# A DLRM kernel on one core: the tower's three steps are spread over three chunks, and the first couple of chunks is contracted before the loop

## The chip, the cores and the metric

One core of a Trainium2 chip. The metric is the device time of one execution in microseconds; the time of a kernel is the median of its runs.

## The reference

512 samples, each with 32 embedding rows of 32 numbers, gathered from 32 tables by `ids`. Two layers of a compressed interaction network follow, and their outputs are only needed summed over the embedding's 32 dimensions. Then 16 context numbers are appended, and a tower of three layers ends in one number for each sample:

```python
e = stack([tbl_f[ids[:, f]] for f in range(32)], axis=1)      # 512 x 32 x 32
x = e
for W in (W0, W1):                                            # 1024x128, 4096x128
    z = einsum('bhd,bmd->bhmd', e, x).reshape(b, -1, 32)
    x = einsum('bpd,pj->bjd', z, W); res.append(x)
z = sum(concatenate(res, axis=1), axis=-1)                    # 512 x 256
h = maximum(concatenate([z, dense_ctx], 1) @ W_top1 + b_top1, 0)   # 272 x 512
h = maximum(h @ W_top2 + b_top2, 0)                                # 512 x 256
y = h @ W_top3                                                     # 256 x 1
```

## The kernel before, in words

The weights W0 and W1 are first contracted with each other into `v_near`, `v_far` and `v_square`, so that for each sample only third-order sums of its embedding rows are needed: sums over the 32 dimensions of products of three fields (and of two fields, for the first layer). This first stage fills about 61 us of the span; the change touches only its end.

The samples then go in 16 chunks of 32. **For a chunk c** POOL gathers the rows with 8 indirect DMAs (L301), up to four chunks ahead. DVE turns them (`turn_rows`, L425 and L426, into `stems` and a PSUM bank) and multiplies pairs of fields (`form_products`, L437 and L442). ScalarE squares some fields and lays the rows out in blocks (`form_blocks`, L504, L506, L513). PE then forms the chunk (`form_chunk`): 32 + 64 + 64 matmuls' worth of small 64 x 64 tiles, on `stems` first (which is how a chunk's start is found in the trace), then on `pairs`, into PSUM banks 0 to 3. DVE copies out the far and field parts (`save_far`, L454, L458), ScalarE the near and square parts (`save_near`, L530, L540). The next chunk's form waits for those copies and for its own blocks and products, since the PSUM banks have one copy. There are two slots of stems, blocks and pairs.

**Two chunks are a couple** (n = 0 to 6; the last two chunks stand alone). PE contracts a couple's copied sums with the v weights in `sum_chunks(n)`: 128 matmul records on `v_far`, `v_near`, `w_sb` and `v_square`, into one bank `ps_parts`. ScalarE copies that (`save_parts`, L548). PE folds it into the interactions `ps_x` by `add_parts` (the matmul on `fold`). Which sums stand behind which chunk is told by `sums_in_turn(c)`: before, couple 0 stands behind chunk 3, couple 1 behind chunk 4, couple 2 behind chunk 5, and then each couple behind its own odd chunk (3 behind 7, 4 behind 9, 5 behind 11, 6 behind 13), so that chunks 6, 8, 10 and 12 have no sums behind them. Chunks 0 to 2 are formed before the loop (`EARLY` = 3).

**Four chunks are a tile of 128 samples**, for which the tower runs: ScalarE copies the interactions (`save_x`, L552), PE multiplies by the context's and the interactions' weights (`tower_step(0)`, first the matmuls on `dense_t`, then on `left_space,top`), ScalarE applies the first activation (L558), PE the second layer, ScalarE its activation (L562), PE the last layer, ScalarE copies y (L567). Before, `tower_in_turn` puts the tower of tile 0 behind chunk 6, of tile 1 behind chunk 8 and of tile 2 behind chunk 12, all three steps in a row on both engines, after ScalarE has copied the chunk, formed the next chunk's blocks and copied the sums. The tower of tile 3 stands after the loop and isn't touched.

The order on each engine is written out by hand; each engine works its own list off in order, and semaphores (`wait_ge`, `then_inc`) tie the lists together. In the loop before, ScalarE's list for chunk c is: save_near(c), form_blocks(c + 1), save_parts, and in chunks 6, 8 and 12 save_x and three steps. PE's: form_chunk(c), add_parts, sum_chunks, and in those chunks three steps. All matmuls but the transposes have the line L639 in the trace, since a helper issues them. The input DMAs are issued on SP's queue at the start.

Of the kernel before, what the change touches and what calls it, by code (L numbers as in the profile page):

```python
# [41 lines left out]
NC = T * CT  # L42
# [12 lines left out]
def build(nc, dense_ctx, ids, table, starts, w_top1, b_top1, w_top2, b_top2, w_top3, w0, w1, out):  # L55
    with ExitStack() as ctx:
# [51 lines left out]
        def chunk_of(sums, c):  # L108
            return sums[c // 2 % KEPT][:, :, c % 2 * X:(c % 2 + 1) * X]
# [62 lines left out]
        def near_row(s, quarter, i):  # L172
            return 4 * sum(F4 - r for r in range(1, s)) + quarter * (F4 - s) + i
# [66 lines left out]
        EARLY = 3  # L240

        def sums_in_turn(c):

            if c < 2 * EARLY - 1:
                return c - EARLY, c - EARLY + 1
            if c < NC - 2:
                return c // 2, c // 2 + c % 2
            return c - NC + 2 + NP - 1, c - NC + 2 + NP

        def tower_in_turn(c):  # L250
            return {6: 0, 8: 1, 12: 2}.get(c)

        def v_bank(n):
            return 4 + n % 3
# [51 lines left out]
        def _(dve):  # L306
# [15 lines left out]
            for at, first, second in ((0, (0, F4), (F4, HALF)), (SQ, (0, HALF), (HALF, F)),  # L322
                                      (LW - SQ, (HALF, HALF + F4), (HALF + F4, F))):
                a, c = slice(*first), slice(*second)
                n = (a.stop - a.start) * (c.stop - c.start)
# [5 lines left out]
            for s in range(1, F4):  # L331
                n, start = F4 - s, near_row(s, 0, 0)
# [78 lines left out]
            def add_moved(k):  # L411

                dve.wait_ge(v_saved, k + 1)
                dve.wait_ge(v_turned, k + 1)
                v = v_near[:, k * HPB:(k + 1) * HPB, :].rearrange("p h j -> p (h j)")
                nc.vector.tensor_tensor(v, v, psum[:, v_bank(NEAR_AT + k), :], ALU.add).then_inc(v_added, 1)
# [31 lines left out]
            def save_far(c):  # L448
                if c // 2 >= KEPT:
                    dve.wait_ge(parts_summed, c // 2 - KEPT + 1)  # L450
                dve.wait_ge(far_formed, c + 1)
                far = chunk_of(far_t, c).rearrange("p h (r x) -> p h r x", r=2)
                if c >= EARLY:
                    nc.vector.tensor_copy(far, far_bank).then_inc(far_saved, 1)  # L454
                for side in range(QPC):
                    fields = side_of(chunk_of(field_t, c), side)
                    for k in range(F // F4):
                        last = nc.vector.tensor_copy(fields[k * F:(k + 1) * F],  # L458
                                                     wide_bank[side * SIDE:side * SIDE + F, k])
                last.then_inc(fields_saved, 1)  # L460
                if c < EARLY:
                    dve.wait_ge(squares_saved, c + 1)
                    nc.vector.tensor_copy(far, far_bank).then_inc(far_saved, 1)
# [22 lines left out]
            save_far(1)  # L486
            for k in range(NN):
                add_moved(k)
            save_far(EARLY - 1)
            for c in range(EARLY, NC):  # L490
                turn_rows(c)
                form_products(c)
                save_far(c)

        @block.scalar
        def _(act):
# [24 lines left out]
            def save_near(c):  # L521
                if c // 2 >= KEPT:
                    act.wait_ge(parts_summed, c // 2 - KEPT + 1)
                if c < EARLY:
                    act.wait_ge(far_formed, c + 1)
                    save_squares(c)
                act.wait_ge(near_formed, c + 1)
                near = chunk_of(near_t, c)
                for r in range(2):
                    nc.scalar.copy(near[:, :, r * X // 2:(r + 1) * X // 2], near_bank[r]).then_inc(near_saved, 1)  # L530
                if c >= EARLY:

                    act.wait_ge(far_saved, c + 1)
                    save_squares(c)
# [15 lines left out]
            def save_x(t):  # L550
                act.wait_ge(x_summed, (t + 1) * 2 if t < T - 1 else NP + 1)
                nc.scalar.copy(inter, ps_x).then_inc(x_saved, 1)  # L552

            def tower_step(k, t):

                if k == 0:
                    act.wait_ge(h1_summed, t + 1)
                    nc.scalar.activation(hid1, ps_h1, ACT.Relu).then_inc(h1_ready, 1)  # L558
                if k == 1:
                    act.wait_ge(h2_summed, t + 1)  # L560
                    for m in range(M2):
                        last = nc.scalar.activation(hid2[:, m, :], ps_h2[:, m, :], ACT.Relu,  # L562
                                                    bias=bias2[:, m:m + 1])
                    last.then_inc(h2_ready, 1)
                if k == 2:
                    act.wait_ge(y_summed, t + 1)
                    nc.scalar.copy(y_row[:, t * P:(t + 1) * P], ps_y).then_inc(y_saved, 1)  # L567
# [37 lines left out]
            save_near(EARLY - 1)  # L605
            for _ in form_blocks(EARLY):
                pass
            for c in range(EARLY, NC):
                save_near(c)
                if c < NC - 1:  # L610
                    for _ in form_blocks(c + 1):
                        pass
                first, last = sums_in_turn(c)
                for n in range(first, last):
                    save_parts(n)
                t = tower_in_turn(c)
                if t is not None:
                    save_x(t)
                    for step in range(3):
                        tower_step(step, t)  # L620
            save_x(T - 1)

            for half in range(2):
# [13 lines left out]
        def _(pe):  # L637
# [3 lines left out]
            def form_chunk(c):  # L641
                pe.wait_ge(blocks_ready, c + 1)
                pe.wait_ge(products_ready, c + 1)
                slot = c % SLOTS
                halves = [slice(n * SIDE, (n + 1) * SIDE) for n in range(2)]
                if c:
                    pe.wait_ge(fields_saved, c)
                    pe.wait_ge(squares_saved, c)
                    pe.wait_ge(far_saved, c)
                for n in range(QUAD):  # L650
                    for side, columns in enumerate(halves):
                        for r, own in enumerate(halves):
                            g = side * QUAD + n
                            mm(psum[columns, 2 + r, WIDE_COL + n * SIDE:WIDE_COL + (n + 1) * SIDE],
                               stems[own, slot, g, :], blocks[own, slot, g, :, :].rearrange("p q h -> p (q h)"),
                               start=True, stop=True, tile_position=(own.start, columns.start))
                for g in range(GC):
                    for half, columns in enumerate(halves):
                        other = slice((1 - half) * HALF, (2 - half) * HALF)
                        for r, own in enumerate(halves):  # L660
                            last = mm(psum[columns, 2 + r, g * F:(g + 1) * F],
                                      pairs[own, slot, g, NEAR + half * SQ:NEAR + (half + 1) * SQ],
                                      blocks[own, slot, g, :, other], start=True, stop=True,
                                      tile_position=(own.start, columns.start))
                last.then_inc(far_formed, 1)
                if c:
                    pe.wait_ge(near_saved, c * 2)
                for g in range(GC):
                    for columns in halves:
                        for r, own in enumerate(halves):  # L670
                            last = mm(psum[columns, r, g * SIDE:(g + 1) * SIDE], pairs[own, slot, g, columns],
                                      blocks[own, slot, g, :, :].rearrange("p q h -> p (q h)"),
                                      start=True, stop=True, tile_position=(own.start, columns.start))
                last.then_inc(near_formed, 1)
# [135 lines left out]
            pe.wait_ge(w0_packed, 16 * Q)  # L810
            pe.wait_ge(v_added, NN)
            pe.wait_ge(v_saved, NEAR_AT)
            added = 0
            for c in range(EARLY, NC):
                form_chunk(c)
                first, last = sums_in_turn(c)
                t = tower_in_turn(c)
                for n in range(added, first if t is None else 2 * t + 2):
                    add_parts(n)
                    added = n + 1  # L820
                for n in range(first, last):
                    sum_chunks(n)
                if t is not None:
                    for step in range(3):
                        tower_step(step, t)
            add_parts(NP)

            pe.wait_ge(y_saved, T - 1)
# [52 lines left out]
```

## Time and profile before

| | us |
|---|---|
| median of 3 runs | 232.84 |
| lowest and highest | 229.06, 234.01 |
| the profiled execution | 229.21 |
| its span in the trace | 227.4 |
| PE busy | 183.0 (80%) |
| DVE busy | 129.8 (57%) |
| ScalarE busy | 116.4 (51%) |
| POOL busy | 131.2 (58%) |

The profile shows one execution. Its own time is the one to hold the span against; the median is over three other runs. Busy time is the sum of the times in which an engine had an instruction running. A PE record's end is modelled, and neighbouring matmuls overlap by some tens of nanoseconds, so that the start of one group to the start of the next is the safer measure. "idle before <- X" tells how long an engine stood still in front of an instruction and whose end came last before it began; "issue" means that nothing which the profile shows was waited for. The granted clock is 1.00 at 2.4 GHz and 0.50 at 1.2 GHz.

### The profile page before, as it was taken

How to read it: one execution, taken by the hardware profiler on the slowest of the kernel's cores; microseconds unless marked ns; L12 is line 12 of the kernel's file. 1: busy time of each engine (PE TensorE's matmuls, PEld its weight loads, DVE VectorE, ACT ScalarE, POOL GpSimd, SP SyncE). 2: the span in 40 equal slices, each digit the busy share in tenths (PEclk: the TensorE clock that was granted, in tenths of full speed). 3: DMA queues.
4: the chain of work that ended last, by engine and by line, in shares of the span. 5: the costliest groups of instructions: out<-in, count | busy, mean ns of one | idle time of the engine just before them, and what ended most of it. 6: DMA issues, size and time to landing. Idle time of an engine off the chain costs nothing.

```text
span 227.4 us, 9260 instructions
## 1 busy us (share of the span) xinstructions
PE 183.0 (80%) x4074; PEld 156.6 (69%) x4074; DVE 129.8 (57%) x445; ACT 116.4 (51%) x320; POOL 131.2 (58%) x150
## 2 busy tenths in 40 slices
PE   3699999886548999893689937898299567999796
PEld 3255554675447999893678927797299566998785
DVE  4705899999849273919219190284673820649600
ACT  2146879894623554537318081282736632547532
POOL 5777878877777777777777777777772000000000
PEclk9999999999956999998599976999679956999999
DMA  5994000010000000000010000000000000000000
GB/s 137 281 262 124 10 12 12 8 17 14 16 17 14 17 17 17 15 17 17 12 17 18 17 14 14 14 17 14 17 16 10 4 0 3 3 3 7 3 6 0
DMA packets 12492, 7.03 MB, mean 31 GB/s; under 512 B 3346, under 2 KB 12178, under 8 KB 12452
## 3 DMA queue, kind: packets, MB, share of 16 engines
q1 hardware_dynamic: 8356, 4.33, 7.6%
q0 software_dynamic: 4096, 2.11, 5.5%
q8 instruction: 32, 0.52, 1.0%
q14 instruction: 8, 0.07, 0.1%
HBM read 6.43 MB, written 0.00 MB: 28 GB/s over the span
## 4 chain that ended last, share of the span: by engine, by line
PE 72%; ACT 18%; issue 4%; DMA 3%; DVE 2%; SPq 1%; ACTq 0%; DVEq 0%
PE psum L639 70%; ACT blocks L513 4%; ACT w_sb L540 3%; DMA w_sb<-in_L_rec_W 3%; ACT left_space L540 2%; ACT near_first L530 2%; PE psum L687 2%; ACT left_space L530 1%; ACT left_space L562 1%; ACT v_far L519 1%; ACT left_space L558 1%; ACT stems L504 1%; DVE pairs L437 1%; ACT pairs L506 1%; DVE pairs L442 1%
## 5 line engine op out<-in xcount | busy, mean ns | idle before, releaser
L301 POOL DMA_INDIRECT rows<-in_rows,idx x128 | 130.0, 1015 | 40.3 <-issue 38.4
L639 PE MATMUL psum<-blocks,pairs 64*64 64x32 f32 (+1 forms) x2048 | 38.7, 230 | 3.5 <-issue 3.5
L639 PE MATMUL psum<-left_space,top 128*128 128x128 f32 (+1 forms) x144 | 25.5, 346 | 17.6 <-ACT left_space L552 13.1
L639 PEld LDWEIGHTS psum<-blocks,pairs 64*64 64x64 f32 x2048 | 36.7, 146 | 4.2 <-issue 4.1
L639 PEld LDWEIGHTS psum<-left_space,top 128*128 128x128 f32 (+1 forms) x144 | 22.2, 241 | 20.3 <-ACT left_space L552 13.7
L454 DVE COPY left_space<-psum 128x512 f32<-128x512 f32 x8 | 5.5, 692 | 44.9 <-PE psum L639 44.9
L513 ACT COPY blocks<-stems 32x256 f32<-32x256 f32 x64 | 25.5, 398 | 0.6
L639 PE MATMUL psum<-w_rest,w_sb 128*128 128x400 f32 x64 | 24.4, 546 | 0.9 <-DMA w_sb<-in_L_rec_W 0.9
L437 DVE TENSOR_TENSOR pairs<-psum,stems 128x224 f32<-128x224 f32 (+6 forms) x112 | 23.9, 284 | 0.5
L639 PEld LDWEIGHTS psum<-w_rest,w_sb 128*128 128x128 f32 x64 | 13.3, 209 | 11.9 <-issue 4.8
L639 PE MATMUL psum<-blocks,stems 64*64 64x64 f32 x512 | 12.0, 236 | 11.5 <-ACT blocks L513 6.2
L442 DVE TENSOR_TENSOR pairs<-psum,stems 128x512 f32<-128x512 f32 x32 | 20.5, 682 | 0.0
L639 PEld LDWEIGHTS psum<-blocks,stems 64*64 64x64 f32 x512 | 9.8, 144 | 15.0 <-issue 8.4
L540 ACT COPY w_sb<-psum 32x128 f32<-32x128 f32 x64 | 16.5, 258 | 6.8 <-PE psum L639 6.0
L530 ACT COPY near_first<-psum 128x512 f32<-128x512 f32 x16 | 8.6, 589 | 20.4 <-PE psum L639 20.3
L458 DVE COPY w_sb<-psum 32x128 f32<-32x128 f32 x64 | 18.1, 283 | 1.4 <-PE psum L639 0.6
L530 ACT COPY left_space<-psum 128x512 f32<-128x512 f32 x16 | 8.6, 589 | 19.7 <-PE psum L639 19.7
L458 DVE COPY left_space<-psum 32x128 f32<-32x128 f32 x64 | 18.1, 283 | 0.8
L579 ACT COPY left_space<-psum 128x800 f32<-128x800 f32 x16 | 13.2, 826 | 10.3 <-PE psum L639 9.9
L454 DVE COPY w_space<-psum 128x512 f32<-128x512 f32 x5 | 3.5, 692 | 24.8 <-PE psum L639 24.8
L540 ACT COPY left_space<-psum 32x128 f32<-32x128 f32 x64 | 16.5, 258 | 0.8
L639 PE MATMUL psum<-v_near,left_space 128*64 128x128 f32 (+1 forms) x320 | 15.4, 273 | 0.0
(82 smaller groups left out, 236.2 us busy)
## 6 DMA issues: line engine op xcount, KB each, us to landing
w_sb<-in_L_rec_W SPq DMA_DIRECT2D x4, 512.0 KB, 7.9
rows<-in_rows,idx POOLq DMA_INDIRECT x128, 2.4
top<-in_W_top SPq DMA_DIRECT2D x2, 512.0 KB
w_space<-in_L_rec_W SPq DMA_DIRECT2D x2, 256.0 KB, 3.0
w_sb<-in_L_rec_W SPq DMA_DIRECT2D x4, 128.0 KB, 5.2
ids_sb<-in_ids SPq DMA_DIRECT2D x1, 64.0 KB, 1.8
dense<-in_dense_ctx SPq DMA_DIRECT2D x1, 32.0 KB, 5.0
top_ctx<-in_W_top SPq DMA_DIRECT2D x1, 32.0 KB
```

The lines of the kernel that those rows point to most:

```text
L301: pool.indirect_dma_start(rows[:, c % CT, j * D:(j + 1) * D], None, table, bass.IndirectOffsetOnAxis(idx[:, g:g + 1], 0)).then_inc(gathere ...
L437: nc.vector.tensor_tensor(own[:, :, start:start + 4 * n].rearrange("p g (u i) -> p g u i", u=4), by_quarter[:, :, :, 0:n], fields[:, :, :, ...
L442: last = nc.vector.tensor_tensor(own[:, :, start:start + SQ].rearrange("p g (i j) -> p g i j", i=F4), by_quarter[:, :, 2 * half, :].unsque ...
L454: nc.vector.tensor_copy(far, far_bank).then_inc(far_saved, 1)
L458: last = nc.vector.tensor_copy(fields[k * F:(k + 1) * F], wide_bank[side * SIDE:side * SIDE + F, k])
L504: nc.scalar.activation(stems[:, slot, :, F:WIDE], fields[:, :, HALF:F], ACT.Square)
L513: last = nc.scalar.copy(blocks[own, slot, :, q % TWO, :], fields[own, :, :])
L530: nc.scalar.copy(near[:, :, r * X // 2:(r + 1) * X // 2], near_bank[r]).then_inc(near_saved, 1)
L540: last = nc.scalar.copy(squares[k * F:(k + 1) * F], wide_bank[side * SIDE + F:(side + 1) * SIDE, k])
L579: nc.scalar.copy(left[:, 2 * k * LW:2 * (k + 1) * LW].rearrange("p (h w) -> p h w", h=2), psum[:, b:b + 2, 0:LW]).then_inc(left_saved, 1)
L639: return nc.tensor.matmul(*args, **kw)
L687: last = nc.tensor.transpose(psum[:, v_bank(n), i * J:(i + 1) * J], rows_, ident[:, :])
```

## The change

It has three edits. (a) `sum_chunks(0)` on PE and `save_parts(0)` on ScalarE move ahead of the loop, and `sums_in_turn` puts couple 1 behind chunk 3, nothing behind chunk 4, and the rest as before. (b) DVE does turn_rows(3) and form_products(3) ahead of save_far(2). (c) The tower: on ScalarE the copy of the interactions moves to the start of chunks 6, 8 and 12; the activation of step 0 stands in the same chunk after save_near and ahead of form_blocks, step 1's likewise one chunk later, and step 2's copy of y two chunks later, at the start. On PE step 0 stands behind the form of chunks 6, 8 and 12, step 1 one chunk later ahead of that chunk's sums, step 2 two chunks later behind the form. `add_parts` now adds all that is outstanding up to the next couple, in a tower chunk too. No computation is added or left out.

```diff
         def sums_in_turn(c):
-            if c < 2 * EARLY - 1:
-                return c - EARLY, c - EARLY + 1
             if c < NC - 2:
                 return c // 2, c // 2 + c % 2
             return c - NC + 2 + NP - 1, c - NC + 2 + NP
-        def tower_in_turn(c):
-            return {6: 0, 8: 1, 12: 2}.get(c)
+        TOWER_AT = (6, 8, 12)
...
             for k in range(NN):
                 add_moved(k)
+            turn_rows(EARLY)
+            form_products(EARLY)
             save_far(EARLY - 1)
-            for c in range(EARLY, NC):
+            save_far(EARLY)
+            for c in range(EARLY + 1, NC):
                 turn_rows(c)
                 form_products(c)
                 save_far(c)
...
+            save_parts(0)
             for c in range(EARLY, NC):
+                if c - 2 in TOWER_AT:
+                    tower_step(2, TOWER_AT.index(c - 2))
+                if c in TOWER_AT:
+                    save_x(TOWER_AT.index(c))
                 save_near(c)
+                for step in range(2):
+                    if c - step in TOWER_AT:
+                        tower_step(step, TOWER_AT.index(c - step))
                 if c < NC - 1:
                     for _ in form_blocks(c + 1):
                         pass
                 first, last = sums_in_turn(c)
                 for n in range(first, last):
                     save_parts(n)
-                t = tower_in_turn(c)
-                if t is not None:
-                    save_x(t)
-                    for step in range(3):
-                        tower_step(step, t)
...
+            sum_chunks(0)
             added = 0
             for c in range(EARLY, NC):
                 form_chunk(c)
+                if c - 2 in TOWER_AT:
+                    tower_step(2, TOWER_AT.index(c - 2))
                 first, last = sums_in_turn(c)
-                t = tower_in_turn(c)
-                for n in range(added, first if t is None else 2 * t + 2):
+                for n in range(added, first):
                     add_parts(n)
-                    added = n + 1
+                added = first
+                for step in range(2):
+                    if c - step in TOWER_AT:
+                        tower_step(step, TOWER_AT.index(c - step))
                 for n in range(first, last):
                     sum_chunks(n)
-                if t is not None:
-                    for step in range(3):
-                        tower_step(step, t)
             add_parts(NP)
```

## Rows read from the trace of the kernel before

**Rows 1.** The page: busy time of each engine, and the granted clock in 40 slices.
```profile
PE 183.0 (80%) x4074; PEld 156.6 (69%) x4074; DVE 129.8 (57%) x445; ACT 116.4 (51%) x320; POOL 131.2 (58%) x150
...
PEclk9999999999956999998599976999679956999999
```

**Rows 2.** The page: the chain of work that ended last, by engine.
```profile
PE 72%; ACT 18%; issue 4%; DMA 3%; DVE 2%; SPq 1%; ACTq 0%; DVEq 0%
```

**Rows 3.** Table of waits: who waited for whom, us in total, times, longest.
```profile
PE psum L639 <- ACT left_space L552: 13.1, 3, 4.7
...
PE psum L639 <- ACT blocks L513: 6.2, 2, 4.9
...
PE psum L639 <- issue: 4.1, 7, 1.1
```

**Rows 4.** PE in order of time: chunk 2's end, starts of chunks 3, 6, 7, 10 to 13.
```profile
60.29 0.69 PE L639 MATMUL psum<-blocks,pairs 64*64 64x64 f32 x30 [1.06 <-issue]
65.71 1.13 PE L639 MATMUL psum<-blocks,stems 64*64 64x64 f32 x32 [4.73 <-DVE pairs L442]
...
100.85 0.69 PE L639 MATMUL psum<-blocks,stems 64*64 64x64 f32 x32
...
117.07 0.69 PE L639 MATMUL psum<-blocks,stems 64*64 64x64 f32 x32
...
154.61 0.69 PE L639 MATMUL psum<-blocks,stems 64*64 64x64 f32 x32
...
163.38 1.14 PE L639 MATMUL psum<-blocks,stems 64*64 64x64 f32 x32 [4.86 <-ACT blocks L513]
...
175.37 0.69 PE L639 MATMUL psum<-blocks,stems 64*64 64x64 f32 x32
...
193.30 0.69 PE L639 MATMUL psum<-blocks,stems 64*64 64x64 f32 x32
```

**Rows 5.** PE in order of time: chunk 8, its tower, and chunk 9's start.
```profile
128.18 0.69 PE L639 MATMUL psum<-blocks,stems 64*64 64x64 f32 x32
...
131.00 0.66 PE L639 MATMUL psum<-fold,left_space 128*128 128x64 f32 x4
131.59 1.15 PE L639 MATMUL psum<-dense_t,top_ctx 17*128 17x128 f32 x8
136.94 3.78 PE L639 MATMUL psum<-left_space,top 128*128 128x128 f32 x16 [4.20 <-ACT left_space L552]
141.41 2.05 PE L639 MATMUL psum<-left_space,top 128*128 128x128 f32 x16 [0.69 <-ACT left_space L558]
144.17 0.60 PE L639 MATMUL psum<-left_space,top 128*1 128x128 f32 x4 [0.72 <-ACT left_space L562]
144.70 0.69 PE L639 MATMUL psum<-blocks,stems 64*64 64x64 f32 x32
```

**Rows 6.** ScalarE in order of time, in the same stretch.
```profile
131.18 1.07 ACT L530 COPY near_first<-psum 128x512 f32<-128x512 f32 x2 [2.52 <-PE psum L639]
...
134.45 0.31 ACT L504 ACTIVATE stems<-stems 128x128 f32<-128x128 f32 x1
...
134.86 1.63 ACT L513 COPY blocks<-stems 32x256 f32<-32x256 f32 x4
136.51 0.37 ACT L552 COPY left_space<-psum 128x256 f32<-128x256 f32 x1
140.76 0.60 ACT L558 ACTIVATE left_space<-psum 128x512 f32<-128x512 f32 x1 [3.87 <-PE psum L639]
...
144.81 0.26 ACT L567 COPY y_row<-psum 1x128 f32<-1x128 f32 x1 [0.69 <-PE psum L639]
```

**Rows 7.** Stretches of 0.25 us, PE alone: busy (count), granted clock, DMA, GB/s.
```profile
133.75:134.00 0.25, 0.00 (x0) 0.96 0.00 0
...
161.25:161.50 0.25, 0.00 (x0) 0.58 0.00 0
```

**Rows 8.** The gathers' line on POOL: ns min/median/max, first and last start us.
```profile
L301 POOL DMA_INDIRECT rows<-in_rows,idx x128: 943/947/5632, 3.6 to 171.3; - x128
```

## The prediction

> **What bounds the kernel now.** I read the page's busy shares first. PE is busy for 80% of the span, and the granted clock falls below full in several slices [rows 1]. The chain of waits then puts 72% of the span on PE and 18% on ScalarE [rows 2], so the end is set by one alternation: PE forms a chunk, ScalarE copies it out and builds the next operands, PE goes on. The table of waits names where PE stands still [rows 3]: three times for the copy of the interactions (L552), 13.1 us in all, and twice for the operand blocks (L513), 6.2 us. Last I read PE's order of time, by the matmuls on `stems` that begin each chunk [rows 4, 5].
>
> An odd chunk runs to the next one in 9.91 us (chunk 9, 144.70 to 154.61): a form of 2.82 us (128.18 to 131.00) and some 7.1 us of sums, behind which ScalarE's copies vanish. An even chunk has no sums, and takes 8.77 us (chunk 10, 154.61 to 163.38), 4.86 of it idle before the next blocks [rows 4]. The even chunks with a tower take 16.22 us (chunk 6), 16.52 (chunk 8) and 17.93 (chunk 12) [rows 4, 5], for there ScalarE copies the chunk, builds blocks and only then copies the interactions, and PE and ScalarE hand the tower's steps back and forth with nothing beside them [rows 5, 6]. Those three intervals are what the change rewrites.
>
> **ScalarE's row, from which I build the new intervals** [rows 6]. After a form starts at 128.18, the near copy starts at 131.18, so 3.00 us later. Copies last 3.27 us (131.18 to 134.45), blocks 2.04 (134.45 to 136.49), the copy of the interactions 0.37, the first hidden layer 0.60, the copy of y 0.26. On PE [rows 5] the fold starts the next work 0.59 us later (131.00 to 131.59), the context part lasts 1.15, the first layer 3.78 at half clock, the second 2.05 at full clock with the same sixteen records, the last step 0.60. I take 2.05 for the first layer too: it now follows a form without idle time. A hand-over is some 0.04 us.
>
> **Chunk 6.** The interactions are copied ahead of the near copy, hidden by the form. PE: form 2.82, fold 0.59, context 1.15, layer one 2.05, ends at 6.61. ScalarE's copies end at 3.00 + 3.27 = 6.27, so it waits to 6.65, then 0.60 and 2.04: chunk 7 starts at 9.33. From 16.22 that is a gain of 6.9.
>
> **Chunk 8** also takes step three of tower 0. PE: form 2.82, y to 3.42. ScalarE copies y to 3.72; the fold ends at 4.01, the interactions are copied to 4.42, near starts at 4.45, copies end at 7.72, plus 0.60 and 2.04: chunk 9 starts at 10.4. From 16.52: 6.1. The wait for y on PE, ahead of the context part, is over at 3.76, before the fold is.
>
> **Chunk 12** has no y, but the interactions wait for the fold at 3.48: copied to 3.89, near at 3.92, copies to 7.19, then 0.60 and 2.04: 9.9. From 17.93: 8.0. Together the three give 21.0.
>
> **What is added elsewhere.** Step two moves in front of the sums of chunks 7, 9 and 13: 2.05 each. ScalarE's second activation there hides behind 7 us of sums. Chunk 7 loses its fold to chunk 6, 0.59. So 3 x 2.05 - 0.59 = 5.6. Step three at chunks 10 and 14 has no sums in front of ScalarE: the near copy starts after y and its copy, 0.75 us later, twice: 1.5. Net gain behind chunk 6: 21.0 - 7.1 = 13.9.
>
> **The first couple.** DVE turns and multiplies chunk 3 ahead of copying chunk 2. That is worth the 4.73 us idle at 65.71 [rows 4] for PE, whose first sums can now start at 60.98, where chunk 2 ends. DVE's late copy of chunk 2 hides behind those sums; without them it would stand in front of chunk 3. But the sums are used up sooner: chunk 4 is left without any and takes the exposed interval. My walk: 60.98, sums 7.1 (68.1), chunk 3 with its fold and the second couple 9.91 + 0.59 (78.6), chunk 4 bare 8.77 (87.4), chunk 5 after an idle wait, at the price of chunk 11, 11.99 (163.38 to 175.37), gives 99.4. I add one `issue` stall of 1.1, the longest of the seven [rows 3], since these forms come without a pause before them: 100.5, against 100.85. The whole early part brings about 0.4: its wait is not removed but moved to chunk 4. The Trainium skill (Runtime: NRT & Kernel Launch, Instruction fetch mechanics) calls the cost of refilling a sequencer's instructions mostly hidden; by that the stall is nothing and the total 1.1 us lower. The rows have 4.1 us of such unexplained waits on PE, so I keep mine.
>
> **The clock.** A form after a long idle wait is slow: chunk 11, after 4.86 us, takes 11.99 us where chunk 9 takes 9.91, so 2.08 more. The granted clock goes from full to half while PE waits: at about 133.98 (idle since 132.74, so 1.24 us in) at the earliest, at 161.29 (idle since 158.52, so 2.77) at the latest of the five falls in the loop [rows 7]. My three new tower chunks leave PE idle for 2.7 us (chunk 6: 6.61 to 9.33) and 3.3 (chunks 8 and 12), so I expect a fall in each, though the loop has shown no wait of about 3 us: bounds 0 and 3 x 4 us (twice the price, if the clock stays low into step two), taken 3 x 2.08 = 6.2, the nearest row.
>
> **Sum.** Span 227.4 - 0.4 - 13.9 + 6.2 = 219.3; with 1.8 us around the span in the profiled execution (229.21 less 227.4), 221. Form starts of 2.5 us, as chunk 12 has, would take some tenths off each tower chunk; I say **220.5**. That execution is 1.6% below the median of the runs shown, 232.84; I do not add the difference, because I cannot say what made the others longer, but the upper end allows for it. About 2% is what this measurement can tell from no change, so under 228.2 counts as faster.
>
> POOL and SP get no instruction. POOL's last gather starts at 171.3 [rows 8] whatever PE does, while chunk 15 is formed at about 203 in my walk, so rows are not late.
>
> **Rivals.** (1) The clock holds, because the tower's first layer keeps PE occupied right before the wait: no 6.2, so 214 to 216. For it: the idle times are shorter than most in the rows. Against it: the falls come within 2.8 us. 0.17. (2) The clock returns late: after one of the new waits it stays at half through the sums, whose 7.1 us then double: about 228, within 2%; with two, 235. For it: chunk 12's interval is 1.4 longer than chunk 8's with the same tower in it. Against it: chunk 11 recovered within its own interval. 0.07 for the first, 0.01 for the second. (3) The gathers become the bound and the kernel is slower. A gather takes 0.947 us in the median, but 5.632 at worst [rows 8]. If DVE's denser work held one gather of each chunk from 4 to 15 to that, the last would start 12 x 4.7 = 56 us later, at 227, and the end would be near 245. It decides once the 96 gathers are 32 us longer in sum, and makes it slower from some 42. Against it: the same DVE work has run beside the median gather all through the loop. 0.03. The Trainium skill (SBUF — State Buffer, SBUF: two separate sides) has this as a trap, VectorE locking GpSimd out while it writes descriptors. (4) The change doesn't hide what it says: ScalarE's activation now precedes the blocks, and if step one ended late, all of it would stand in front of the next chunk. At half clock it ends 1.7 us later each time: 225. 0.10.
>
> **Chances.** Forecast, two or three falls of the clock: 0.62, 216 to 223. With (1) and (4), faster is 0.89; within 2% 0.07; slower 0.04. The range 213.5 to 227 takes in both clock bounds.
>
> **What would show it.** No PE wait on L552 over 1 us; the starts of chunks 6 to 7, 8 to 9 and 12 to 13 in 9 to 10.5 us; a new wait of 5 us on L513 after chunk 4; chunk 6 starting within a microsecond of 100.85; half clock after chunks 4, 6, 8, 10 and 12. Wrong would be chunk 6 starting several microseconds earlier, full clock behind the towers, or VectorE waiting for `rows`.

## The result and the profile after

The changed kernel takes 218.35 us (median of 4 runs, 218.06 to 219.15), the kernel before 233.43 (229.06 to 238.28). The ratio for fast runs alone is 0.948 (95% interval 0.937 to 0.959), and the ratios below are of that kind; the two medians give 0.935, as the longer runs of before have a lower mean granted clock (one set: 227.43 us at 0.916, 234.92 at 0.875). The forecast was 220.5 with a range of 213.5 to 227. The profiled executions are 218.23 us with a span of 216.4, and 229.21 with 227.4, so 11.0 us lie between the two traces.

The page, the busy line and the granted clock, and from the table of waits what PE waited for (us in total, times, longest). The lines have moved by up to four: L643 is what L639 was, L514 is L513, L553 is L552, and L440 is L442.

```profile
PE 181.2 (84%) x4074; PEld 157.0 (73%) x4074; DVE 129.7 (60%) x445; ACT 115.4 (53%) x320; POOL 130.6 (60%) x150
...
PEclk9999999967999999599969998899769995999999
```

```profile
PE psum L643 <- ACT blocks L514: 15.3, 5, 4.9
...
PE psum L643 <- DVE pairs L440: 5.1, 1, 5.1
...
PE psum L643 <- issue: 2.4, 5, 1.3
```

The 13.1 us for the copy of the interactions in [rows 3] are gone: PE no longer waits for that copy in the loop. In its place stand five waits for the next blocks instead of two, 15.3 us, and the wait for VectorE's products is as long as before (5.1 against the 4.73 of [rows 4]), at another chunk. The granted clock still falls five times in the loop.

PE in order of time, the starts of chunks 3 to 13, against [rows 4, 5]:

```profile
68.22 0.69 PE L643 MATMUL psum<-blocks,stems 64*64 64x64 f32 x32
...
78.59 0.69 PE L643 MATMUL psum<-blocks,stems 64*64 64x64 f32 x32
...
87.00 1.13 PE L643 MATMUL psum<-blocks,stems 64*64 64x64 f32 x32 [5.08 <-DVE pairs L440]
...
99.02 0.69 PE L643 MATMUL psum<-blocks,stems 64*64 64x64 f32 x32
...
108.14 0.69 PE L643 MATMUL psum<-blocks,stems 64*64 64x64 f32 x32 [2.75 <-ACT blocks L514]
...
121.29 0.69 PE L643 MATMUL psum<-blocks,stems 64*64 64x64 f32 x32
...
131.93 0.69 PE L643 MATMUL psum<-blocks,stems 64*64 64x64 f32 x32 [3.22 <-ACT blocks L514]
...
145.08 0.69 PE L643 MATMUL psum<-blocks,stems 64*64 64x64 f32 x32
...
154.34 1.13 PE L643 MATMUL psum<-blocks,stems 64*64 64x64 f32 x32 [4.95 <-ACT blocks L514]
...
166.85 0.69 PE L643 MATMUL psum<-blocks,stems 64*64 64x64 f32 x32
...
176.43 0.69 PE L643 MATMUL psum<-blocks,stems 64*64 64x64 f32 x32 [3.23 <-ACT blocks L514]
```

Chunk 8's stretch on PE and on ScalarE, against [rows 5, 6]:

```profile
124.46 0.60 PE L643 MATMUL psum<-left_space,top 128*1 128x128 f32 x4
124.98 0.66 PE L643 MATMUL psum<-fold,left_space 128*128 128x64 f32 x4
125.57 1.15 PE L643 MATMUL psum<-dense_t,top_ctx 17*128 17x128 f32 x8
126.66 2.05 PE L643 MATMUL psum<-left_space,top 128*128 128x128 f32 x16
```

The first row is the first activation of chunk 6, for the sum there:

```profile
105.43 0.60 ACT L559 ACTIVATE left_space<-psum 128x512 f32<-128x512 f32 x1 [0.41 <-PE psum L643]
...
125.09 0.26 ACT L568 COPY y_row<-psum 1x128 f32<-1x128 f32 x1 [3.31 <-PE psum L643]
125.68 0.37 ACT L553 COPY left_space<-psum 128x256 f32<-128x256 f32 x1 [0.33 <-PE psum L643]
125.95 1.08 ACT L531 COPY near_first<-psum 128x512 f32<-128x512 f32 x2
...
129.22 0.60 ACT L559 ACTIVATE left_space<-psum 128x512 f32<-128x512 f32 x1
129.84 0.31 ACT L505 ACTIVATE stems<-stems 128x128 f32<-128x128 f32 x1
...
130.25 1.62 ACT L514 COPY blocks<-stems 32x256 f32<-32x256 f32 x4
```

The first layer runs at full clock (2.05 us, 3.78 before) while ScalarE copies the chunk, and ScalarE never waits between the interactions at 125.68 and the last block at 131.87: its list alone sets chunk 9's start at 131.93. The three intervals that held a whole tower take 9.12, 10.64 and 9.58 us, where they took 16.22, 16.52 and 17.93.

### The profile page after: what moved, and what is told of

Its sections match the earlier page's. It is cut to its first block, busy times and chain, and to the rows that moved or that the text cites. A ratio compares the mean times of both kernels' runs of the same rounds, so it can differ in the third digit from the quotient of the medians.

```text
span 216.4 us, 9260 instructions
## 1 busy us (share of the span) xinstructions
PE 181.2 (84%) x4074; PEld 157.0 (73%) x4074; DVE 129.7 (60%) x445; ACT 115.4 (53%) x320; POOL 130.6 (60%) x150
## 4 chain that ended last, share of the span: by engine, by line
PE 59%; DVE 16%; ACT 13%; issue 5%; DMA 3%; POOL 3%; DVEq 0%
PE psum L643 57%; DVE moved_near L380 4%; ACT blocks L514 3%; DMA rows<-in_rows,idx 3%; POOL rows L299 3%; ACT w_sb L541 3%; DVE pairs L435 2%; PE psum L691 2%; DVE moved_far L359 2%; ACT left_space L541 2%; DVE pairs L440 2%; ACT near_first L531 1%; DVE moved_far L371 1%; ACT left_space L531 1%; DVE w_sb L456 1%
## 5 line engine op out<-in xcount | busy, mean ns | idle before, releaser
L643 PE MATMUL psum<-blocks,pairs 64*64 64x64 f32 (+1 forms) x2048 | 42.9, 245 | 2.0 <-issue 2.0
L643 PEld LDWEIGHTS psum<-blocks,pairs 64*64 64x64 f32 x2048 | 40.8, 160 | 2.6 <-issue 2.6
L643 PE MATMUL psum<-blocks,stems 64*64 64x64 f32 x512 | 12.4, 242 | 22.8 <-ACT blocks L514 15.3
L643 PEld LDWEIGHTS psum<-blocks,stems 64*64 64x64 f32 x512 | 10.1, 150 | 26.2 <-ACT blocks L514 21.4
L514 ACT COPY blocks<-stems 32x256 f32<-32x256 f32 x64 | 25.5, 398 | 0.6
L643 PE MATMUL psum<-w_rest,w_sb 128*128 128x400 f32 x64 | 22.0, 502 | 1.9 <-DVE w_rest L326 1.0
L643 PE MATMUL psum<-left_space,top 128*128 128x128 f32 (+1 forms) x144 | 21.5, 308 | 0.2 <-ACT left_space L635 0.2
L643 PEld LDWEIGHTS psum<-w_rest,w_sb 128*128 128x128 f32 x64 | 11.9, 189 | 11.8 <-ACT left_space L580 3.4
L440 DVE TENSOR_TENSOR pairs<-psum,stems 128x512 f32<-128x512 f32 x32 | 20.5, 679 | 0.0
L643 PEld LDWEIGHTS psum<-left_space,top 128*128 128x128 f32 (+1 forms) x144 | 18.6, 206 | 1.8 <-ACT left_space L635 0.6
L549 ACT COPY left_space<-psum 128x256 f32<-128x256 f32 x9 | 3.4, 372 | 25.3 <-PE psum L643 25.3
L643 PE MATMUL psum<-v_near,left_space 128*64 128x128 f32 (+1 forms) x320 | 15.2, 273 | 0.0
```

The source lines that it names most:

```text
L440: last = nc.vector.tensor_tensor(own[:, :, start:start + SQ].rearrange("p g (i j) -> p g i j", i=F4), by_quarter[:, :, 2 * half, :].unsque ...
L514: last = nc.scalar.copy(blocks[own, slot, :, q % TWO, :], fields[own, :, :])
L643: return nc.tensor.matmul(*args, **kw)
```

## The experiments

**The two halves of the change, each alone.** First the couple, without the tower's edits:

```diff
         def sums_in_turn(c):
-            if c < 2 * EARLY - 1:
-                return c - EARLY, c - EARLY + 1
...
+            turn_rows(EARLY)
+            form_products(EARLY)
             save_far(EARLY - 1)
+            save_far(EARLY)
...
+            save_parts(0)
...
+            sum_chunks(0)
```

The last two lines stand ahead of the loop, `save_parts(0)` in ScalarE's list and `sum_chunks(0)` in PE's.

> Edits (a) and (b) alone; the tower stands as in the kernel before. My theory (the first wait is only moved to chunk 4): chunk 6 starts near 99.0 us, where the changed kernel has it, against 100.85 before, and the span is 1 to 2.5 us below 227.4. Rival (the 4.73 us wait ahead of chunk 3 is removed for good, and the tower's part is smaller than thought): chunk 6 starts at 96 or earlier, and the span is 4.5 us or more below.

```profile
97.87 0.69 PE L641 MATMUL psum<-blocks,stems 64*64 64x64 f32 x32
...
160.92 1.14 PE L641 MATMUL psum<-blocks,stems 64*64 64x64 f32 x32 [4.86 <-ACT blocks L514]
...
174.35 0.69 PE L641 MATMUL psum<-blocks,stems 64*64 64x64 f32 x32
```

These are its PE starts of chunks 6, 11 and 12. Chunk 6 comes 3.0 us earlier than before, 0.4 of it from the first stage (chunk 2 starts at 56.54, before at 56.98), so the gain there is 2.6, more than I expected and less than the rival's. Yet the span is 227.3 against 227.4, without the 1 to 2.5 us that my theory wanted: chunk 11 takes 13.43 us instead of 11.99, and the last chunk and the end 17.7 instead of 16.0. The median is 231.77 (229.09 to 240.53, 6 runs) against 233.48 of before beside it (227.51 to 238.56), a difference that such spreads don't tell from none. What the couple is worth by itself at the end stays open; it is small.

Then the tower alone, with sums and VectorE's order as before (the diff of the front part without these lines).

> Edit (c) alone; sums and DVE's order as in the kernel before. My theory: chunk 6 starts near 100.9, the three intervals from chunks 6, 8 and 12 take 9 to 10.7 us as in the changed kernel, and the span is 217 to 219, so nearly all of the gain. Rival (the two parts need each other): the span is over 221.

219.38 us (218.39 to 219.71), 0.939 of before, interval 0.936 to 0.943, span 217.9. Its chunk 3 waits again, and chunk 6 starts where it did before:

```profile
66.42 1.14 PE L641 MATMUL psum<-blocks,stems 64*64 64x64 f32 x32 [5.30 <-DVE pairs L442]
...
101.35 0.69 PE L641 MATMUL psum<-blocks,stems 64*64 64x64 f32 x32
```

Chunks 6, 8 and 12 take 9.08, 10.39 and 9.56 us. So the tower's part makes nearly the whole gain. What the couple adds to it, 1.0 us in the medians and 1.5 in the spans (0.65 of that before chunk 2 starts), isn't told from noise, as the two kernels' runs overlap.

**The interactions copied late.** The steps stay spread, but ScalarE's copy goes back behind the blocks:

```diff
-                if c in TOWER_AT:
-                    save_x(TOWER_AT.index(c))
                 save_near(c)
...
                     save_parts(n)
+                if c in TOWER_AT:
+                    save_x(TOWER_AT.index(c))
+                    tower_step(0, TOWER_AT.index(c))
```

> The changed kernel, but ScalarE copies the interactions in chunks 6, 8 and 12 after the next chunk's blocks, as before, with the first activation behind it; the three steps stay spread over three chunks. My theory (the copy's place decides whether step one fits into the wait): PE waits for it about 4 us again, the clock falls before step one, which then takes 3.8 instead of 2.05, so the intervals of chunks 6, 8 and 12 are 11.5 to 13 us, and the span is 5 to 9 us above 216.4. Rival (the spreading alone brings the gain, since PE waits for blocks there anyway): the span is within 2 us of 216.4.

223.83 us (222.66 to 225.24), 0.960 of before, span 222.2, 5.8 above the changed kernel's. PE's rows behind its chunk 6:

```profile
106.95 1.08 PE L643 MATMUL psum<-fold,left_space 128*128 128x64 f32 x4 [5.88 <-ACT left_space L553]
107.97 2.07 PE L643 MATMUL psum<-dense_t,top_ctx 17*128 17x128 f32 x8
109.97 3.78 PE L643 MATMUL psum<-left_space,top 128*128 128x128 f32 x16
113.68 1.13 PE L643 MATMUL psum<-blocks,stems 64*64 64x64 f32 x32
```

The fold waits 5.88 us, since it may not overwrite the interactions that ScalarE still has to copy, and the first layer then runs at half clock in front of chunk 7, which starts 15.3 us after chunk 6 instead of 9.1. That is more than I expected for this chunk, as I had not counted the fold; chunks 8 and 12 take 13.3 and 12.2. Copying the interactions first is a third to a half of the gain.

**PE kept occupied in the waits.** Nothing reads what these matmuls write:

```diff
+            FILL = {4: 17, 6: 8, 8: 10, 10: 17, 12: 10}
...
+                for _ in range(FILL.get(c, 0)):
+                    mm(psum[:, 5, 2 * P:3 * P], top2[:, 0, 0:P], top2[:, 1, 0:P], start=True, stop=True)
                 for n in range(first, last):
                     sum_chunks(n)
```

> The changed kernel with extra matmuls on weights that nothing reads (62 in all, each two records of 128 x 128) in PE's waits after chunks 4, 6, 8, 10 and 12: 17, 8, 10, 17, 10, sized to end some 0.5 us before the next blocks are there. My theory (the form after each wait is slow since the granted clock falls): the clock stays at full, the intervals of chunks 5, 7, 9, 11 and 13 go from 12.0, 13.2, 13.2, 12.5, 15.1 to 9.9, 11.9, 11.9, 9.9, 11.9, so some 10 us in all: a span of 205 to 208. Rival (the forms are slow for another reason, as fetching of instructions or PSUM being copied at the same time): the intervals stay within 0.5 us each, and the span is 216 or more.

210.98 us (208.12 to 212.52), 0.896 of before, interval 0.891 to 0.902. The granted clock by slices, PE's row of waits at `issue`, and the form of chunk 11:

```profile
PEclk9999999985999999999999999999999999999979
```

```profile
PE psum L643 <- issue: 5.1, 6, 1.5
```

```profile
149.95 0.69 PE L643 MATMUL psum<-blocks,stems 64*64 64x64 f32 x32 [1.10 <-ACT blocks L514]
150.47 1.58 PE L643 MATMUL psum<-blocks,pairs 64*64 64x32 f32 x96
153.22 0.69 PE L643 MATMUL psum<-blocks,pairs 64*64 64x64 f32 x32 [1.17 <-issue]
```

The clock holds from chunk 3 on, and falls once more only in the last tower. Chunks 5, 7, 9, 11 and 13 take 11.37, 12.35, 11.76, 11.03 and 12.99 us, so 6.4 less together than 12.02, 13.15, 13.15, 12.51 and 15.11. The theory wanted some 10. Two of the other runs held the clock at 1.000 throughout, with spans of 206.3 and 208.1, at the theory's upper end; the profiled one has 210.2. Where a form ran slowly at half clock, it now stops in the middle with nothing shown to wait for: 3.9 us in these five chunks (1.45, 0.32, 0, 1.17, 0.93), against 0.3 in the same chunks of the changed kernel. That the fall of the clock costs time in the form behind it is shown, and so is that the gain is less than the slow rows say: the slow form leaves time for what is then missing (the last section says what that is).

Are the stalls the added instructions' fault? The same, with 32 matmuls of 256 columns for the 62 of 128:

```diff
-            FILL = {4: 17, 6: 8, 8: 10, 10: 17, 12: 10}
+            FILL = {4: 9, 6: 4, 8: 5, 10: 9, 12: 5}
```

> As the run that kept PE occupied, but with 32 extra matmuls of 256 columns in place of 62 of 128, so about the same PE time and half the added instructions. There the clock held in the loop, but PE's waits for nothing the profile shows (issue) rose from 2.4 to 5.1 us. Theory A (the added instructions bring the stalls): they fall back towards 2.5 us and the span is 205 to 208. Theory B (a form at full clock takes its instructions faster than they come, with or without additions): they stay at 4 us or more and the span is 208 to 210.

212.07 us (210.47 to 213.52), 0.921 of before, span 211.7, and the waits do not fall:

```profile
PE psum L643 <- issue: 6.4, 7, 1.6
```

Theory A falls. B has its waits, though the profiled span is beyond the 210 that it gave (the four runs: 208.6 to 211.7). The clock falls once here, not in the last tower but at 189.97, in the sums behind chunk 14, after a wait at `issue` of 1.37 us.

**ScalarE's list.** The blocks go ahead of the activations and of the copies of y:

```diff
-                if c - 2 in TOWER_AT:
+                if c - 2 in TOWER_AT and c in TOWER_AT:
                     tower_step(2, TOWER_AT.index(c - 2))
...
                 save_near(c)
-                for step in range(2):
-                    ...
                 if c < NC - 1:
                     for _ in form_blocks(c + 1):
                         pass
+                if c - 2 in TOWER_AT and c not in TOWER_AT:
+                    tower_step(2, TOWER_AT.index(c - 2))
+                for step in range(2):
+                    ...
```

> The changed kernel with ScalarE's list reordered: the next chunk's blocks come right behind save_near, the two activations of the tower after them, and the copies of y at chunks 10 and 14 too. My theory (behind an even chunk ScalarE's list sets the next form, so each us that leaves it is a us of the end): chunk 6's interval goes from 9.1 to 8.1 us, chunk 8's from 10.6 to 10.0, chunk 12's from 9.6 to 9.0, chunks 10's and 14's are 0.5 to 0.7 shorter: a span of 212 to 214. Rival (PE's step one or VectorE's products come last there, so the order doesn't matter): the span is within 1 us of 216.4.

213.2 us (212.48 to 213.62), 0.925 of before, span 211.3. Chunks 6, 8, 10, 12 and 14 take 8.43, 9.90, 8.57, 8.90 and 8.35 us instead of 9.12, 10.64, 9.26, 9.58 and 8.63, 3.1 less in all. PE now waits for VectorE's products at three chunks instead of one (5, and now 7 and 11), and for blocks at three instead of five:

```profile
PE psum L645 <- DVE pairs L440: 11.5, 3, 5.1
PE psum L645 <- ACT blocks L514: 6.2, 3, 2.6
```

So ScalarE's order did set these starts, up to where VectorE's products come last (chunks 7 and 11). The span of 211.3 is a little below the forecast. The other 2.0 us are chunk 9, 11.93 instead of 13.15, and an earlier start of chunk 6 (98.17), which I had not expected.

**Work in place of waiting.** The near part of the sums of couples 1 and 4 goes behind the bare chunks 4 and 10:

```diff
+        LATE_NEAR = {3: 1, 9: 4}
...
-                for n in range(added, first):
+                limit = first - 1 if c - 1 in LATE_NEAR else first
+                for n in range(added, limit):
                     add_parts(n)
...
+                if c - 1 in LATE_NEAR:
+                    sum_chunks(LATE_NEAR[c - 1], 1)
...
                 for n in range(first, last):
-                    sum_chunks(n)
+                    sum_chunks(n, 0 if c in LATE_NEAR else None)
```

The second argument picks a part of the sums: 1 is the near part alone, 0 all but that.

> The changed kernel with the near part (64 records, 3.5 us) of the sums of couples 1 and 4 moved from behind chunks 3 and 9 to behind chunks 4 and 10, which have no sums; couple 1 and 4 are copied out and folded one chunk later. My theory (the waits after bare chunks are what is left, and work of 3.5 us fits into them for nothing): chunk 3's interval goes from 10.4 to 8.4 us, chunk 9's from 13.2 to 9.5 or less, chunks 4's and 10's stay, chunks 5 and 11 get 0.7 to 2 us shorter if the clock holds: a span of 206 to 210. Rival (the forms and copies around them are the bound, and moved sums come back as waits for blocks after chunks 3 and 9): the span is over 213.

209.98 us (208.87 to 210.72), 0.911 of before, interval 0.904 to 0.918, span 208.9. Its starts of chunks 3, 4, 9 and 10:

```profile
67.42 0.69 PE L647 MATMUL psum<-blocks,stems 64*64 64x64 f32 x32
...
75.85 0.69 PE L647 MATMUL psum<-blocks,stems 64*64 64x64 f32 x32 [1.18 <-ACT blocks L515]
...
129.79 0.83 PE L647 MATMUL psum<-blocks,stems 64*64 64x64 f32 x32 [3.22 <-ACT blocks L515]
...
139.88 0.69 PE L647 MATMUL psum<-blocks,stems 64*64 64x64 f32 x32 [0.35 <-ACT blocks L515]
```

Chunk 3 takes 8.43 us instead of 10.37, chunk 9 10.09 instead of 13.15 (9.5 or less was expected), and chunks 5 and 11 take 11.46 and 10.46 instead of 12.02 and 12.51. The waits of [rows 4]'s kind at bare chunks are room, and this fills two of them with work that had to be done anyhow. But chunk 4 did not stay as it was: it takes 9.81 us instead of 8.41, 1.47 of it in a wait at `issue`. So moving couple 1 gains 1.1 us over chunks 3 to 5, and moving couple 4 gains 5.5 over chunks 9 to 11.

Both together, and once more beside the next run:

> Both of the foregoing, the near sums late and the blocks ahead of the activations. If the two gains add, the span is 3 to 4 us below that of the late near sums alone, so 203 to 206; if they share the same waits, it is within 1.5 us of it.

> The kernel with late near sums and blocks first once more, beside the one kept occupied, for the spread of its runs and its ratio. Expected: 202 to 210 us again, with a median of 205 to 208, the longer runs those with a lower mean clock.

207.34 us (201.99 to 210.12) and 207.10 (205.11 to 210.55), the second 0.903 of before, interval 0.892 to 0.915. It is 11 us faster than the changed kernel, but only 2.6 to 2.9 below the late sums alone, between the two forecasts, and its runs lie far apart. In both profiled executions the clock falls again at chunk 5, which takes 13.58 and 13.73 us where the late sums alone had 11.46. The mean clock goes with the time only in part: 201.99 us at 0.983, 205.86 at 0.950, 208.83 at 0.959, 210.12 at 0.951. The waits at `issue` differ too: 1.5 us in the profiled execution of 205.86, 5.9 in that of 210.55.

Last, this kernel with PE kept occupied as well:

```diff
+            FILL = {4: 5, 6: 6, 8: 8, 10: 4, 12: 8}
```

> The kernel with late near sums and blocks first, with extra matmuls on weights that nothing reads (31, of 128 columns) in the waits left after chunks 4, 6, 8, 10 and 12: 5, 6, 8, 4, 8, each group some 0.5 us shorter than its wait. My theory (what is left to gain there, and the spread between its runs, 202 to 210 us, is the granted clock): the clock stays at full in the loop, chunk 5's interval goes from 13.6 back to 11.5 us or less and chunk 13's from 14.5 to 12 to 13, the time is 199 to 203 us and the runs lie within 3 us. Rival (stalls at issue take it back, as they did for the changed kernel kept occupied): 203 us or more, with 5 us or more of such waits.

208.03 us (207.78 to 209.30), 0.912 of before. The granted clock by slices, and the wait:

```profile
PEclk9999999999999999999999999999999999997999
```

```profile
PE psum L649 <- issue: 9.0, 8, 1.5
```

The spread is gone, as my theory said, and chunk 5 takes 11.78 us, near the 11.5 that it gave, but the time is not better: the rival holds. With the clock at full nearly everywhere, eight waits at `issue` of up to 1.54 us take back what it gives. Against the same kernel without the extra matmuls (the execution with a span of 204.1; the one of 208.7 already has 5.9 us of such waits), chunks 5 and 13 are 4.5 us shorter together; chunks 4, 7, 9, 12 and 14 are 7.5 longer, with 6.3 us of such waits in them.

## Why the prediction was right

**The bound and the three intervals** were right, and for the reason given: ScalarE's rows added up gave 9.33, 10.4 and 9.9 us, and 9.12, 10.64 and 9.58 were measured. Chunk 6's sum holds a wait of 0.38 for step one, and the trace has 0.41 (at 105.43). The run with late interactions shows the counter-case: its copy stands behind the blocks again, and the three intervals take 15.3, 13.3 and 12.2. That it ends at 223.8 us, near the fourth rival's 225, is chance, as that rival had step one late by its clock and not by the copy. **The added steps** were right in kind: step two costs 2.05 us at full clock (chunk 9 kept occupied takes 11.76, against 9.91 in [rows 4, 5], so 1.85 more). Step three costs less than the 0.75 forecast: chunk 10 takes 9.26 instead of 8.77, chunk 14 8.63 instead of 8.35.

**The first couple**: the wait did move from ahead of chunk 3 to behind chunk 4, 5.08 us, with the form behind it slow. It ends with VectorE's products, at 86.90, where the prediction named ScalarE's blocks; those end at 86.82, so both come together. Forecast for the start of chunk 6 was 100.5, measured 99.02, which is not within a microsecond of 100.85 either. The failed part is the stall of 1.1 us that I added: no new one appeared, the one of 1.29 at 60.47 stands where 1.06 stood in [rows 4]. Without it my walk says 99.4. The Trainium skill (Runtime: NRT & Kernel Launch, Instruction fetch mechanics), which calls such costs mostly hidden, came nearer for this kernel; in the three runs whose clock was kept up, six to eight refills were not hidden, with 5.1 to 9.0 us of waits at `issue` (see the last section).

**The clock** fell in all five places, but behind the three new waits it did so only once the next chunk ran. Stretches of 0.5 us of the changed kernel: length, busy time of PE, PEld, DVE, ACT and POOL, granted clock, DMA share, GB/s:

```profile
109.00:109.50 0.50, 0.50 (x46) 0.50 (x40) 0.00 (x0) 0.00 (x0) 0.20 (x2) 0.91 0.00 0
133.00:133.50 0.50, 0.50 (x42) 0.50 (x38) 0.00 (x0) 0.00 (x0) 0.33 (x1) 0.81 0.00 0
177.50:178.00 0.50, 0.50 (x38) 0.50 (x34) 0.00 (x0) 0.00 (x0) 0.00 (x0) 0.68 0.00 0
```

Chunks 7, 9 and 13 began at 108.14, 131.93 and 176.43, so the falls came some 1.3 us into them, 4.0 to 4.6 us after PE had ended the tower's first layer, where [rows 7] had 1.24 to 2.77 from its stop. I had taken 2.08 us for each. Against the same chunks kept occupied, less those chunks' stalls (12.35 - 0.32, 11.76, 12.99 - 0.93), they cost 1.1, 1.4 and 3.1: 5.6 together against 6.2. The first rival, a clock that holds, was wrong, as was the second, though chunk 13's step two at half clock (3.78 us) is a small piece of it. In the loop the gathers never came last: VectorE's only wait for `rows` is that of the first stage, 8.9 us, and 8.8 before. The second rival's 235 us is within 2% of 232.84, so its 0.01 belonged to that class and not to slower.

Of the 2.9 us by which the span was forecast too long, 1.4 are the start of chunk 6, and chunks 7 and 9 were shorter by 2.4 than forecast, chunk 13 longer by 1.3; the rest are tenths. So the total is nearer than its terms in part by luck, as these errors go both ways.

## What to carry to other kernels

When two engines hand short steps back and forth, look for the wait that one of them has anyhow, and put one step into each: the gain is the interval before, less the list of the engine that comes last in the interval after, and that list can be added up row by row. Then read again which intervals are bare, because work moved to cover one wait uncovers another. A wait that drops the clock can cost less than its slow rows say, for at full clock another limit may stand right behind, as the fetching of instructions did here.

## What had not been expected of the hardware

Small matmuls at full clock ran into waits that the profile gives no releaser: 2.4 us in the changed kernel (mean granted clock 0.921), 5.1 with PE kept occupied (0.976), 6.4 (0.984) and 9.0 (0.992), always in or right after a form, where 160 matmul records of 64 x 64 tiles go through in 2.5 us. What they wait for can be read from the traces. The page counts a DMA queue of the kind `instruction` (transfers, MB, share of 16 engines):

```profile
q8 instruction: 32, 0.52, 1.0%
```

These are transfers of 16,384 bytes, 32 in the changed kernel and 33 in the one with 124 more matmul records. The trace's DMA records give their times. In the last run one begins at 180.63, seen as a burst in a stretch of 0.25 us in which nothing else is moved, and ends at 182.03; PE stands still from 181.94 to 183.48:

```profile
180.50:180.75 0.25, 0.25 (x32) 1.00 0.35 66
```

```profile
183.48 0.34 PE L649 MATMUL psum<-blocks,pairs 64*64 64x64 f32 x6 [1.54 <-issue]
```

In all twelve traces, each of the 64 waits at `issue` after 55 us ends 2.2 to 2.9 us after such a transfer began. So what PE waits for there is its instructions. In the changed kernel a transfer begins in each of the five slow forms (88.34, 109.68, 133.78, 154.55 and 177.43), but only the last shows a wait, of 0.27 us: a form at half clock leaves time for it, and one at full clock often does not. This rests on the times; no run changed the fetching itself.
